# Packed polar rows loaded for both images at once, their low halves made by GpSimd, and maxima turned by transposes

## The diff under test

Sphere convolution: the scratch tensor is laid out image, row, channel, width in place of image, channel, row, width, so that one DMA loads a piece for both images. ScalarE writes the scaled packed rows twice, rounded (`qn_high`) and in full (`qf`, one buffer), and GpSimd subtracts the two in one operation over both images; VectorE did that before, from `xq`. The SyncE queue refills `xq` once ScalarE has read it. Attention: the maxima are stored tile by head, and one transpose per tile replaces a matmul per tile and head; a turn ahead of the first group is no longer made.

```diff
-    nmx = g_.sb("nmx", [P, 2, HPF, WT, DH], F32R)
+    nmx = g_.sb("nmx", [P, 2, WT, HPF, DH], F32R)
...
-        if n % PER_G == M_AT and n // PER_G + 1 < NG:
+        if n % PER_G == M_AT and 0 <= n // PER_G + 1 < NG:
...
                 for t in range(WT):
-                    for h in range(HPF):
-                        ins = nc.tensor.matmul(ps_c[h * DH:(h + 1) * DH, e % RING, t * P:(t + 1) * P],
-                                               nmx[:, g % 2, h, t].bitcast(F32), eye[:, :], start=True, stop=True)
+                    ins = nc.tensor.transpose(ps_c[:, e % RING, t * P:(t + 1) * P],
+                                              nmx[:, g % 2, t].bitcast(F32).rearrange("p h d -> p (h d)"), eye[:, :])
...
-    packed_by = [16 * B * sum(len(pieces[k]) for k in range(n % XS, n + 1, XS)) for n in range(NU)]
+    packed_by = [16 * sum(len(pieces[k]) for k in range(n % XS, n + 1, XS)) for n in range(NU)]
...
-                        sp.wait_ge(q_low, packs_by[k - XS + 1])
+                        sp.wait_ge(q_full, packs_by[k - XS + 1])
                 for slot, row, n, at in pieces[k]:
-                    for b in range(B):
-                        sp.dma_start(xq[slot * C:(slot + n) * C, k % XS, b],
-                                     xd[b, :, row:row + n, at:at + W].rearrange("c r w -> r c w")).then_inc(q_in[k % XS], 16)
+                    sp.dma_start(xq[slot * C:(slot + n) * C, k % XS],
+                                 xd[:, row:row + n, :, at:at + W].rearrange("b r c w -> (r c) b w")).then_inc(q_in[k % XS], 16)
...
-                        sp.dma_start(xd[b, :, half * ROWS:(half + 1) * ROWS, k * W:(k + 1) * W], xin[b, :, r0:r0 + ROWS, :]).then_inc(doubled, 16)
+                        sp.dma_start(xd[b, half * ROWS:(half + 1) * ROWS, :, k * W:(k + 1) * W],
+                                     xin[b, :, r0:r0 + ROWS, :].rearrange("c r w -> r c w")).then_inc(doubled, 16)
...
+            def low_pairs(k):      # GpSimd; VectorE's low_pairs and its calls are gone
+                if pieces[k]:
+                    pool.wait_ge(q_full, packs_by[k + 1])
+                    nc.gpsimd.tensor_tensor(qp[1][:, k % XS], qf[:, :], qp[0][:, k % XS].bitcast(F32), ALU.subtract).then_inc(q_low, 1)
...
                 if s0 == 0:
+                    if k >= 2:
+                        low_pairs(k - 1)
                     pool.wait_ge(coef_in[k % CS], (k // CS + 1) * 16)
...
                     act.wait_ge(q_in[k % XS], packed_by[k])
-                    for b in range(B):
-                        ins = nc.scalar.activation(qp[0][:, k % XS, b], xq[:, k % XS, b], ACT.Copy, scale=scale[:, 0, b:b + 1])
+                    if packs_by[k]:
+                        act.wait_ge(q_low, packs_by[k])
+                    for dst in (qp[0][:, k % XS], qf):
+                        for b in range(B):
+                            ins = nc.scalar.activation(dst[:, b], xq[:, k % XS, b], ACT.Copy, scale=scale[:, 0, b:b + 1])
                     ins.then_inc(q_full, 1)
...
-    xd = dram("polar_rows", (B, C, 2 * ROWS, 2 * W))
+    xd = dram("polar_rows", (B, 2 * ROWS, C, 2 * W))
```

More of the change, by code:

```diff
@@ L613, in attention @@
     V = g_.sb("v", [P, 2, WT, P])
-    nm = g_.sb("nm", [P, 2, HPF, WT])
-    nmx = g_.sb("nmx", [P, 2, HPF, WT, DH], F32R)
+    nm = g_.sb("nm", [P, 2, WT, HPF])
+    nmx = g_.sb("nmx", [P, 2, WT, HPF, DH], F32R)
     mh = g_.sb("mh", [P, 2, W], F32R)
@@ L640, in attention @@
             turn["keys", n, 0], turn["keys", n, 1] = len(turn), len(turn) + 1
-        if n % PER_G == V_AT and n // PER_G + 1 < NG:
+        if n % PER_G == V_AT and 0 <= n // PER_G + 1 < NG:
             turn["values", n // PER_G + 1] = len(turn)
-        if n % PER_G == M_AT and n // PER_G + 1 < NG:
+        if n % PER_G == M_AT and 0 <= n // PER_G + 1 < NG:
             turn["maxima", n // PER_G + 1] = len(turn)
@@ L862, in maximum @@
                 dve.wait_ge(scored, e + 1)
-                nc.vector.tensor_reduce(nm[:, g % 2, h, t:t + 1], ps_a[:, e % RING], AX_X, ALU.max, negate=True).then_inc(maxed, 1)
+                nc.vector.tensor_reduce(nm[:, g % 2, t, h:h + 1], ps_a[:, e % RING], AX_X, ALU.max, negate=True).then_inc(maxed, 1)
             def split_maxima(g):
@@ L868, in split_maxima @@
                 dve.wait_ge(maxed, (g + 1) * WT * HPF)
-                high, low = (nmx[:, g % 2, :, :, k:k + 1].rearrange("p h t o -> p h (t o)") for k in range(2))
+                high, low = (nmx[:, g % 2, :, :, k:k + 1].rearrange("p t h o -> p t (h o)") for k in range(2))
                 nc.vector.tensor_copy(high, nm[:, g % 2]).then_inc(halved, 1)
@@ L1372, in sphere_conv @@
     xp = [g.sb(f"xn_{k}", [P, XS, B, PAD + W + PAD], F32R) for k in ("high", "low")]
+    qf = g.sb("qf", [P, B, W])
     qp = [g.sb(f"qn_{k}", [P, XS, B, W], F32R) for k in ("high", "low")]
@@ L1503, in _ @@
                     nc.gpsimd.tensor_tensor(tmp[:, q % GS, j], cf, wx[:, variants[s0 + j]], ALU.mult).then_inc(spread, 1)
+            low_pairs(NU - 1)
         @block.vector
@@ L1534, in low_rows @@
                 ins.then_inc(x_low, 1)
-            def low_pairs(k):
-                if pieces[k]:
-                    dve.wait_ge(q_full, packs_by[k + 1])
-                    for b in range(B):
-                        ins = nc.vector.scalar_tensor_tensor(out=qp[1][:, k % XS, b], in0=xq[:, k % XS, b], scalar=scale[:, 0, b:b + 1],
-                                                             in1=qp[0][:, k % XS, b].bitcast(F32), op0=ALU.mult, op1=ALU.subtract)
-                    ins.then_inc(q_low, 1)
             for kx in range(3):
@@ L1569, in _ @@
             low_rows(2)
-            low_pairs(1)
-            low_pairs(2)
             for k in range(NU):
@@ L1594, in _ @@
                     low_columns(k + 2)
-                if k + XS < NU:
-                    low_pairs(k + XS)
             if t_out is not None:
```

## What the kernel has to compute

```
x: (2, 8, 256, 512)                       # batch, channel, height, width
scores = q @ k^T per head; p = exp(scores - rowmax) ; out = p @ v / sum(p)
# sphere convolution, after a normalisation of its input:
# for every output row h and tap (ky, kx): bilinear sample of x at
#   polar row gy(h, ky, kx), azimuth w + dx(h, ky, kx), wrapping in w
y = sum over taps, channels of weight * sample + bias, plus the input as residual
```

## Baseline

| what | value |
|---|---|
| time, median of 3 (lowest to highest) | 2684.82 us (2682.22 to 2687.24) |
| the profiled execution's own time | 2677.65 us |
| its span | 2676.0 us |
| its granted TensorE clock, mean | 0.914 |
| busy: PE / PEld / DVE / ACT / POOL | 2203.1 / 1498.7 / 1439.0 / 914.5 / 914.1 us |
| the chain that ended last, in the packed rows' issues (L1446) | 3.4% of the span |

### One profiled run, no edit

The page is one execution under the profiler, slowest core; times in us unless marked ns, Lnnn a source line. Parts: engine busy times, 40 slices in busy tenths (PEclk is TensorE's granted clock), DMA queues, the critical chain, the costliest instruction groups (busy, mean ns, idle before and its releaser), DMA issues. The chain is left out here.

```text
span 2676.0 us, 38779 instructions
## 1 busy us (share of the span) xinstructions
PE 2203.1 (82%) x13964; PEld 1498.7 (56%) x13964; DVE 1439.0 (54%) x2221; ACT 914.5 (34%) x1701; POOL 914.1 (34%) x652
## 2 busy tenths in 40 slices
PE   1993969999788999964579999999999668865887
PEld 1783844444574444431157877777787445543555
DVE  3442446777245777522535435444544559865865
ACT  1330005555202555500044534444454223312331
POOL 2220054765005667310013322322332335523543
PEclk9996969999896999987889999999999878987989
DMA  5653920110480111055944234334323245524543
GB/s 179 205 207 105 243 73 25 49 45 25 123 211 25 49 37 49 17 182 159 322 162 146 95 130 145 104 121 143 134 93 130 70 130 166 186 68 142 175 156 105
DMA packets 153684, 329.83 MB, mean 123 GB/s; under 512 B 23450, under 2 KB 39578, under 8 KB 145306
## 3 DMA queue, kind: packets, MB, share of 16 engines
q1 hardware_dynamic: 123066, 276.32, 32.4%
q10 hardware_dynamic: 28160, 43.00, 5.0%
q0 software_dynamic: 2304, 8.39, 0.8%
HBM read 234.69 MB, written 80.38 MB: 118 GB/s over the span
## 5 line engine op out<-in xcount | busy, mean ns | idle before, releaser
L863 DVE TENSOR_REDUCE at_nm<-at_ps_a 128x1 f32<-128x512 f32 x512 | 326.3, 679 | 190.1 <-PE at_ps_a L716 190.1
L1278 DVE TENSOR_TENSOR ml_f_low<-ml_f,ml_f_high 128x512 fp32r<-128x512 f32 x128 | 176.8, 1381 | 388.3 <-ACT ml_f_high L1253 388.3
L807 ACT ACTIVATE at_pt<-at_ps_c 128x512 f32<-128x512 f32 x512 | 278.1, 595 | 229.5 <-PE at_ps_c L733 229.5
L1327 POOL TENSOR_TENSOR ml_ht_low<-ml_hf,ml_ht_high 128x512 fp32r<-128x512 f32 x128 | 165.7, 1294 | 543.1 <-ACT ml_hf L1250 543.1
L1199 PE MATMUL ml_ps_o<-ml_f_high,ml_ht_high 128*128 128x512 f32 x512 | 201.4, 393 | 18.6 <-POOL ml_ht_low L1327 9.8
L1249 ACT ACTIVATE ml_ht_high<-ml_ps_h,ml_b1t 128x512 fp32r<-128x512 f32 x128 | 88.3, 690 | 375.4 <-PE ml_ps_h L1188 342.3
L1188 PE MATMUL ml_ps_h<-ml_xt_high,ml_f_high 128*128 128x512 f32 x512 | 205.2, 401 | 10.8 <-issue 7.4
L557 PE MATMUL cv_ps_pc<-at_taps,cv_z 128*128 128x96 f32 x1248 | 155.5, 285 | 66.6 <-DMA cv_z<-z_scratch 66.4
L1188 PE MATMUL ml_ps_h<-ml_xt_high,ml_f_low 128*128 128x512 f32 x512 | 201.9, 394 | 0.0
L1188 PE MATMUL ml_ps_h<-ml_xt_low,ml_f_high 128*128 128x512 f32 x512 | 201.8, 394 | 0.0
L1199 PE MATMUL ml_ps_o<-ml_f_low,ml_ht_high 128*128 128x512 f32 x512 | 199.9, 390 | 0.0
(11 more groups left out here) (214 smaller groups left out, 5118.4 us busy)
## 6 DMA issues: line engine op xcount, KB each, us to landing
ml_f<-in_L_conv_fc_weight SPq DMA_DIRECT2D x64, 1024.0 KB, 4.9
cv_z<-z_scratch SPq DMA_DIRECT2D x104, 384.0 KB, 8.1
z_scratch<-pj_z SPq DMA_DIRECT2D x64, 384.0 KB, 2.3
at_ts<-at_q SPq DMA_DIRECT2D x64, 256.0 KB, 2.5
sa_xw<-x SPq DMA_DIRECT2D x36, 256.0 KB, 5.0
sb_xw<-x SPq DMA_DIRECT2D x36, 256.0 KB, 4.8
pj_x<-in_x SPq DMA_DIRECT2D x4, 2048.0 KB, 15.9
attended<-at_osb SPq DMA_DIRECT2D x32, 256.0 KB, 2.0
```

The costliest lines, as they stand in the source:

```text
L807: nc.scalar.activation(pt[:, t, h], ps_c[:, e % RING], ACT.Exp).then_inc(emptied, 1)
L863: nc.vector.tensor_reduce(nm[:, g % 2, h, t:t + 1], ps_a[:, e % RING], AX_X, ALU.max, negate=True).then_inc(maxed, 1)
L1278: nc.vector.tensor_tensor(f2p[1][:, s % 2], f2[:, s // CH % 2, s % CH], f2p[0][:, s % 2].bitcast(F32), ALU.subtract).then_inc(f2_low, 1)
L1327: nc.gpsimd.tensor_tensor(hT[1][:, s % 2], hf[:, s % 2], hT[0][:, s % 2].bitcast(F32), ALU.subtract).then_inc(h_low, 1)
```

## Timing with the edit

Faster: a run takes 4.9% less time than it did.

| what | before | after |
|---|---|---|
| time, median (lowest to highest) | 2683.52 us (2678.44 to 2687.24) | 2551.97 us (2548.36 to 2556.51) |
| span of the profiled execution | 2676.0 us | 2548.0 us |
| first convolution, from its first coefficient load to that of the second | 278.3 us | 231.7 us |
| second convolution, from its first coefficient load to the end | 272.8 us | 217.7 us |
| attention, from the first scores to the last store | 782.8 us | 771.5 us |

The ratio is 0.9512, with a 95% interval from 0.9488 to 0.9536. In the two traces, whose spans differ by 128.0 us, the two convolutions give 46.6 and 55.1 us, attention 11.3 and the experts, whose code is the same, 10.0; the other 5 us lie ahead of attention and between the stages.

The account below looks back on a forecast made before the run. The prediction took the SyncE queue to bound the sphere convolutions. From 2684.8 us it took 70 us for the two convolutions and 2 us for attention, giving about 2613 us, range 2575 to 2655.

Parts of the forecast that it names:

- The SyncE queue sets the pace in a sphere convolution: Sphere convolutions: the SyncE queue is the limit, with 204 packed-row issues each, about 121 us of queue time.
- A merged issue costs 0.6 to 0.85 us: Sphere convolutions: 102 merged issues take 61 to 87 us, so 34 to 60 us of queue time goes in each.
- Not more than 35 us of a convolution reach the end: Sphere convolutions: of 34 to 60 us of queue time saved in each, 35 us counts, 70 together.
- VectorE loses 30 us of work: Sphere convolutions: VectorE loses 30.3 us of low halves, GpSimd gets perhaps 38 us, ScalarE another 21 us of scaling.
- In attention the turn of maxima stands in the shadow of a reciprocal: Attention: the turn falls from 1.06 to some 0.66 us a group, but the scores' start stays; 2 us for all.
- The strongest way to slower: Sphere convolutions: merged issues cost double and ScalarE, awaiting GpSimd, delays each unit about 1 us; 2700 us, slower at 0.04.

## Review

### Why the prediction was too cautious

The main cause of the measured 131.5 us is the layout of the scratch tensor. With the layout alone, and as many loads as before, the kernel took 2607.0 us beside 2681.1, which is 74.1 us less. The rest: about 21 us came from moving the low halves to GpSimd once the layout had freed the queue, 23 us from the change in attention (half of it in attention, half in the experts), and 11 us from the merging of the loads. The 21 us is an estimate: the changed kernel with one load for each image took 2563.3 us, and the layout and the attention part, if they add up, make 2681.1 - 74.1 - 22.6 = 2584.4 us. No run has the layout and the low halves on GpSimd without the change in attention.

- The SyncE queue sets the pace in a sphere convolution. Right: the layout touches nothing but the loads and writes of that queue, and it gave 74.1 us. With the low halves on GpSimd alone, the kernel got 5.7 us slower (2686.8 us), and ScalarE waited 101.1 us in the second convolution for packed rows, against 77.5 before. Moving that work paid only after the queue had its new loads.
- A merged issue costs 0.6 to 0.85 us, and half as many issues give 35 us for each convolution, 70 together. This step failed, and it is the main one. The halved number gave 3 us while VectorE kept the low halves (2604.2 us beside 2607.0, within the noise) and 11 us in the changed kernel. What gave the time is the layout, a term that the prediction had at nothing, although its line was in the diff. The packed issues had a median of 594 ns before, 420 ns with the layout alone, and 423 ns merged. In the old pattern the slowest dimension of a piece's source was its rows, two in 140 of 204 loads; in the new one it is rows times channels. With the layout alone the trace of the second convolution shows 2472 more small packets for the same bytes, shorter issues (12 of them 5.15 us long in place of 8.07), and coefficient loads on the same queue that land after 4.3 us in place of 7.5. The issues alone are 204 x (594 - 420) ns = 35 us of queue time a convolution, and the convolutions got 32.7 and 39.3 us shorter, so the issues could account for nearly all of it. How the 74 us divide between cheaper issues and sooner landings stays open: no run changed one without the other.
- Not more than 35 us of a convolution reach the end, as TensorE and VectorE come next. Too little: with all parts of the change the two got 46.6 and 55.1 us shorter. The busy times of TensorE before (202.8 us in the second) held stretches at a low granted clock: the clock over that convolution rose from 0.86 to 0.92, and the same matmuls took 188.8 us. With the layout alone they were at 0.92 and 191.4 us already.
- VectorE loses 30 us of work, GpSimd gets perhaps 38, and ScalarE another 21. The sizes on GpSimd and ScalarE were near, 41.4 us and 18.3 (75.9 to 94.2 us busy). But VectorE's busy time in the second convolution is 178.4 us before and 177.6 us after. Where the kernel has the layout and the merged loads and VectorE keeps this work, it is busy for 196.9 us, so the move relieves it by 19 us and not by 30. The rest came back as longer operations on the same data: without the packed rows' low halves VectorE was busy for 148.7 us before, 167.4 with the layout and the merged loads, and 177.6 in the changed kernel. So 19 us of this growth came without GpSimd's new work, and 10 us with it. Given the free queue, the move was worth about 21 us to the kernel with two loads a piece, and 30 us with one (2604.2 - 22.6 - 2552.0); the prediction gave it no gain of its own.
- In attention the turn of maxima stands in the shadow of a reciprocal, so 2 us for all groups. This step failed too. The scores started 0.20 us after the reduction that they wait for; the prediction took this for the delay of the handover, but with transposes they start 0.01 us after it, and in a step without a turn they did so before the change as well. A group takes 18.6 us in place of 18.8, and attention 11 us less in all. With the attention part alone the kernel took 2658.6 us, 22.6 us less.
- The experts were in no term. Four kernels with the old turn have experts of 780.0, 782.7, 783.9 and 785.5 us, four with the transposes 768.8, 770.0, 770.1 and 770.8 us. All of the first four show a granted clock of 0.98 from 1400 to 1900 us, all of the second four 1.00. In that stretch the first four have two pauses of TensorE, 7.2 to 7.7 us together, in which it waits for nothing that the profile shows, with the clock at its lower level for some us behind each (and behind one to three shorter waits), and 22 or 23 packets of the queue that loads instructions; the second four have no such pause, at most one short drop of the clock, and 4 or 5 packets. Eight traces divide this way without an exception, one of them with the transposes as the only change. The old turn is 1088 matmuls in all where the new one is 128 or 136. That the pauses are waits for instructions is likely by this; why the same code of the experts is fetched again in one case and not in the other stays open.
- The strongest way to slower: a merged issue costs twice a single one, and ScalarE waits for GpSimd. Neither came. A merged issue costs less than an old single one, and ScalarE waited for GpSimd 3.7 us in the second convolution. The time given for it was off as well: 1 us in each of 16 units of two convolutions is 32 us, which makes about 2715 us and not 2700.

In the changed kernel the queue has made room for the engines: in one stretch of 50 us of the second convolution TensorE is busy for all 50 at a granted clock of 1.00, VectorE for 48.0 and GpSimd for 47.0.

### What to carry to other kernels

Where a queue of small loads sets the pace, look at the slowest dimension on both sides of a load before counting the loads: a scratch tensor written in the order in which it is read gave 74 us here, and half as many loads gave 3 us on top as long as VectorE was the next limit, which is within the noise. Price every line of a diff, also one that only turns the order of dimensions, and take a gap of 0.2 us between a wait's end and the next start for work that is in the way until a second place shows the bare delay. Measure parts together as well as alone: the same move to GpSimd cost 6 us alone and gave about 21 us with the layout. And look at the stages that a change doesn't touch: the experts gave 10 us.

### What the runs showed of the hardware

- The issue of a load of the same bytes took 594 ns with rows slowest and 420 ns with rows and channels as one dimension, both as medians of 204. By size it was 589 and 420 ns for two rows, 701 and 364 for three, and 295 in both for one row, whose pattern didn't change.
- Two loads merged into one of twice the bytes took no longer to issue (423 ns).
- VectorE's longest operations on unchanged data got longer when GpSimd had its new operations, while the shortest stayed as they were. The low halves of the rows (L1531 before, L1539 after), before:

```profile
L1531 DVE SCALAR_TENSOR_TENSOR sb_xn_low<-sb_xw,sb_scale,sb_xn_high x108: 205/738/1369, 2410.7 to 2637.0; 128x2 fp32r<-128x2 f32 x48, 128x512 fp32r<-128x512 f32 x36, 128x4 fp32r<-128x4 f32 x8, 128x3 fp32r<-128x3 f32 x8
```

and after:

```profile
L1539 DVE SCALAR_TENSOR_TENSOR sb_xn_low<-sb_xw,sb_scale,sb_xn_high x108: 201/753/2453, 2337.8 to 2509.2; 128x2 fp32r<-128x2 f32 x48, 128x512 fp32r<-128x512 f32 x36, 128x4 fp32r<-128x4 f32 x8, 128x3 fp32r<-128x3 f32 x8
```

The longest grew from 1369 to 2453 ns, about as long as one of GpSimd's new operations (2410 ns at the median). It was 1360 and 1358 ns in the other two kernels without these operations (the layout alone, and with merged loads), and 2375 and 2305 ns in the other two with them (alone, and the changed kernel with one load for each image). The sums over the taps on VectorE, which read one operand, stayed at 1439 ns on average for 128x1248 inputs before and after. The Trainium skill ("SBUF — State Buffer", "SBUF: two separate sides") says that the two engines share a pair of ports as an exclusive lock, which a VectorE operation with two inputs in SBUF takes against a GpSimd operation that reads SBUF, and which is held for the whole instruction. The longest durations and the sums agree with it; no run here took the lock away by itself.

- TensorE's granted clock in the experts was 0.98 with the old turn in attention and 1.00 (its upper level, 2.4 GHz) with the transposes, in all eight traces, though attention ends 200 us earlier. In the kernel before, TensorE stood idle for 3.6 us at 1546 us, and the clock was 0.50 (1.2 GHz) for the 5.2 us behind that pause.
